# Graph attention with residual LayerNorm on one core: sharing the operand split of the unit behind a queued one among three engines

### What is the reference?

```python
y = jnp.linalg.norm(x, axis=-1, keepdims=True)
A = x @ x.T / (y @ y.T)
A = A * b
A = jnp.tanh(A / 8.0) * 8.0
A = jnp.exp(A) * A_shape              # A_shape is the adjacency matrix
A = A / jnp.sum(A, axis=-1, keepdims=True)
x_new = (A @ x) @ W.T + bias
return layernorm(x + x_new)           # x: (4096, 128) fp32, adj: (4096, 4096) fp32
```

### Which lines change?

In a unit that follows a queued one, ScalarE makes the first half of DH instead of GpSimd. In those of them up to unit 28, VectorE also makes the second half of DL, and GpSimd makes the second half of DH and the first half of DL. In a queued unit, ScalarE's copy of the second half of DH moves from the middle of the next unit's exponentials to the end of the unit's own work, and GpSimd's second low pass of tile X (low_queued) moves behind its second low pass of tile D. Where a queued unit is followed by a diagonal one and a turned one, the low sum and the addition of its tile X come a unit later. The bias, mean and centring steps of the residual (BIAS, MEAN, CENTRE) go to other units. The arithmetic is the same.

```diff
--- before.py
+++ after.py
@@ -139,7 +139,8 @@
         s_mX = sem("s_mX")
         s_HDP = sem("s_HDP")
         s_HDA = sem("s_HDA")
-        s_LD = sem("s_LD")
+        s_LDP = sem("s_LDP")
+        s_LDV = sem("s_LDV")
         s_PT = sem("s_PT")
         s_HX = sem("s_HX")
         s_XSH = sem("s_XSH")
@@ -182,12 +183,17 @@
         for g, (a, k) in enumerate(places):
             t = Unit()
             t.g, t.a, t.k = g, a, k
+            t.late = False
             t.pair = k < a
             t.split = a >= 2 and (a, k) != places[-1]
             t.d = sum(o.split for o in units)
-            t.highA = g in QUEUED
-            t.dA = sum(o.highA for o in units)
+            t.follows = t.split and g - 1 in QUEUED and g not in QUEUED
+            t.highA = (1,) if g in QUEUED else (0,) if t.follows else ()
+            t.dA = sum(len(o.highA) for o in units)
             t.dP = 2 * t.d - t.dA
+            t.lowV = t.follows and g <= 28
+            t.lV = sum(o.lowV for o in units)
+            t.lP = 2 * t.d - t.lV
             t.q = sum(o.pair for o in units)
             t.queued = g in QUEUED
             t.m = sum(o.queued for o in units)
@@ -200,6 +206,8 @@
             t.tileX = tiles + 1
             tiles += 2 if t.pair else 1
             units.append(t)
+        for last, diagonal, first in zip(units, units[1:], units[2:]):
+            last.late = last.pair and not diagonal.pair and first.turned and first.split
         UNITS = len(units)
         STEPS = UNITS + 3
 
@@ -219,7 +227,7 @@
         last_add = {}
         for g in range(STEPS):
             p2, p3 = unit(g - 2), unit(g - 3)
-            if p3 is not None and p3.pair:
+            if p3 is not None and p3.pair and not p3.late:
                 p3.addX = adds
                 last_add[p3.k] = adds
                 adds += 1
@@ -227,6 +235,10 @@
                 p2.addD = adds
                 last_add[p2.a] = adds
                 adds += 1
+            if p3 is not None and p3.late:
+                p3.addX = adds
+                last_add[p3.k] = adds
+                adds += 1
 
         def previous_pair(t):
             return [o for o in units if o.pair and o.q == t.q - 1][0]
@@ -245,9 +257,9 @@
         FIRST = 2
         ROOTS = 3
         LATER = 5
-        BIAS = [7, 10, 11, 14, 15, 18, 21, 22]
-        MEAN = [9, 11, 13, 15, 17, 20, 22, 24]
-        CENTRE = [10, 14, 15, 18, 21, 22, 25, 25]
+        BIAS = [7, 9, 10, 14, 15, 18, 21, 23]
+        MEAN = [9, 12, 14, 15, 18, 20, 23, 25]
+        CENTRE = [10, 14, 15, 18, 20, 21, 25, 27]
         ORDER = [0, 1, 2, 3, 4, 5, 7, 6]
         LAST = UNITS - NB - 1
         FINISH = {LAST + 3 + n: n for n in range(6)}
@@ -280,7 +292,9 @@
                 if n >= RING:
                     for o in units:
                         if o.tileD == n - RING and o.split:
-                            sp.wait_ge(s_LD, 2 * o.d + 2)
+                            sp.wait_ge(s_LDP, o.lP + (1 if o.lowV else 2))
+                            if o.lowV:
+                                sp.wait_ge(s_LDV, o.lV + 1)
                         elif o.tileD == n - RING:
                             sp.wait_ge(s_aggD, o.g + 1)
                         if o.turned and o.tileX == n - RING:
@@ -413,21 +427,28 @@
             def parts_D(t):
                 if t.d >= 2:
                     pool.wait_ge(s_aggD, t.g - 1)
+                if t.lowV:
+                    pool.wait_ge(s_mD, 2 * t.g + 2)
+                    nc.gpsimd.tensor_copy(DH[t.d % 2][:, 2:C, :], M[slot(t.tileD)][:, 2:C, :]).then_inc(s_HDP, 1)
+                    pool.wait_ge(s_HDA, t.dA + 1)
+                    nc.gpsimd.tensor_tensor(DL[t.d % 2][:, 0:2, :], M[slot(t.tileD)][:, 0:2, :],
+                                            DH[t.d % 2][:, 0:2, :], ALU.subtract).then_inc(s_LDP, 1)
+                    return
                 for h in range(2):
                     part = slice(2 * h, 2 * h + 2)
-                    if t.queued and h == 1:
-                        low_queued(t, 1)
-                    if h == 0 or not t.highA:
+                    if h not in t.highA:
                         pool.wait_ge(s_mD, 2 * t.g + h + 1)
                         nc.gpsimd.tensor_copy(DH[t.d % 2][:, part, :], M[slot(t.tileD)][:, part, :]).then_inc(s_HDP, 1)
                     if t.queued and h == 0:
                         low_queued(t, 0)
-                    if h == 1 and t.highA:
+                    if h in t.highA:
                         pool.wait_ge(s_HDA, t.dA + 1)
                     else:
-                        pool.wait_ge(s_HDP, t.dP + h + 1)
+                        pool.wait_ge(s_HDP, t.dP + (h if not t.highA else 0) + 1)
                     nc.gpsimd.tensor_tensor(DL[t.d % 2][:, part, :], M[slot(t.tileD)][:, part, :],
-                                            DH[t.d % 2][:, part, :], ALU.subtract).then_inc(s_LD, 1)
+                                            DH[t.d % 2][:, part, :], ALU.subtract).then_inc(s_LDP, 1)
+                    if t.queued and h == 1:
+                        low_queued(t, 1)
 
             for J in range(LATER, NB):
                 sums_of_squares(J)
@@ -539,11 +560,11 @@
                 act.wait_ge(s_mX, 2 * t.q + h + 1)
                 nc.scalar.activation(XSH[:, part, :], M[slot(t.tileX)][:, part, :], ACT.Copy).then_inc(s_XSH, 1)
 
-            def high_D(t):
-                part = slice(2, C)
+            def high_D(t, h):
+                part = slice(2 * h, 2 * h + 2)
                 if t.d >= 2:
                     act.wait_ge(s_aggD, t.g - 1)
-                act.wait_ge(s_mD, 2 * t.g + 2)
+                act.wait_ge(s_mD, 2 * t.g + h + 1)
                 nc.scalar.activation(DH[t.d % 2][:, part, :], M[slot(t.tileD)][:, part, :], ACT.Copy).then_inc(s_HDA, 1)
 
             def mean(J):
@@ -573,16 +594,17 @@
                 for h in range(2):
                     if g not in FINISH or h == 0:
                         exponentials(t, h)
-                    if h == 0 and p1 is not None and p1.queued:
-                        high_D(p1)
                     if g in FINISH and h == 0:
                         exponentials(t, 1)
+                    if t.follows and h == 1:
+                        high_D(t, 0)
                     if t.queued and h == 1:
                         high_queued(t, 0)
                     if p1 is not None and p1.turned:
                         high_X(p1, h)
                     if t.queued and h == 1:
                         high_queued(t, 1)
+                        high_D(t, 1)
                     if g in PREP and g > 1 and h == 0:
                         J = PREP[g]
                         operand(J, TZ[:, 0, :])
@@ -793,6 +815,14 @@
                     nc.vector.tensor_tensor(XL[t.q % 2][:, k, :], TZ[:, k % 2, :], XH[t.q % 2][:, k, :],
                                             ALU.subtract).then_inc(s_LX, 1)
 
+            def low_D(t):
+                dve.wait_ge(s_HDP, t.dP + 1)
+                if t.d >= 2:
+                    dve.wait_ge(s_aggD, t.g - 1)
+                dve.wait_ge(s_mD, 2 * t.g + 2)
+                nc.vector.tensor_tensor(DL[t.d % 2][:, 2:C, :], M[slot(t.tileD)][:, 2:C, :], DH[t.d % 2][:, 2:C, :],
+                                        ALU.subtract).then_inc(s_LDV, 1)
+
             def add_X(t):
                 part = flat(acc[:, block_of(t.k), :])
                 dve.wait_ge(s_aggX, t.q + 1)
@@ -831,7 +861,7 @@
 
             for g in range(STEPS):
                 t, p1, p2, p3 = unit(g), unit(g - 1), unit(g - 2), unit(g - 3)
-                if p3 is not None and p3.pair and g < UNITS:
+                if p3 is not None and p3.pair and not p3.late and g < UNITS:
                     add_X(p3)
                 if g == UNITS:
                     reciprocal_of_std(slice(0, C * LATE), 1)
@@ -850,6 +880,8 @@
                         add_X(p2)
                     if g in FINISH and h == 0 and t.pair:
                         masked_X(t, 1)
+                    if p3 is not None and p3.late and h == 1:
+                        add_X(p3)
                     if p1 is not None and p1.turned:
                         low_X(p1, h)
                     if g in PREP and g > 1 and h == 0:
@@ -857,6 +889,8 @@
                         value_low(PREP[g], by_chunk(TZ[:, 1, :]))
                     if g == 0 and h == 0:
                         sums_of_squares(3)
+                if t is not None and t.lowV:
+                    low_D(t)
                 if g == 0:
                     largest_weight()
                     sums_of_squares(4)
@@ -988,18 +1022,20 @@
                     pe.wait_ge(s_acc, previous_close(t).addD + 1)
                 for c in range(C):
                     m = C * t.k + c
-                    if c == 2 and t.highA:
+                    if c % 2 == 0 and c // 2 in t.highA:
                         pe.wait_ge(s_HDA, t.dA + 1)
                     elif c % 2 == 0:
```

(14 more changed lines are left out.)

### What did one profiled run look like?

How to read it: one execution, slowest core, us unless ns; L and a number is a source line. 1 busy time by engine, 2 the same in 40 slices (tenths; PEclk the granted TensorE clock), 3 DMA queues, 4 the chain that set the end, 5 groups by cost and what they waited for, 6 DMA issues and landing times.

```text
span 335.2 us, 4809 instructions
## 1 busy us (share of the span) xinstructions
PE 319.0 (95%) x1646; PEld 170.0 (51%) x1646; DVE 246.1 (73%) x363; ACT 255.5 (76%) x428; POOL 278.4 (83%) x200
## 2 busy tenths in 40 slices
PE   6899999999999999999999999989999999999994
PEld 5555544555455445544555554444545455464564
DVE  4999985679567685579777477686868678687776
ACT  6877696678867979678968759776869669788595
POOL 2551369978999999999999999999998969879745
PEclk9999999999999999999999999999999999999999
DMA  6999946976696499968499888869999997924006
GB/s 190 409 414 416 419 205 123 380 282 252 117 383 252 79 303 320 306 281 330 108 305 331 225 364 290 208 269 248 397 205 372 248 363 234 305 38 87 2 2 250
DMA packets 63480, 86.43 MB, mean 258 GB/s; under 512 B 51552, under 2 KB 52320, under 8 KB 55264
## 3 DMA queue, kind: packets, MB, share of 16 engines
q1 hardware_dynamic: 63312, 86.06, 79.1%
q10 hardware_dynamic: 144, 0.07, 0.1%
HBM read 71.43 MB, written 2.10 MB: 219 GB/s over the span
## 4 chain that ended last, share of the span: by engine, by line
PE 61%; ACT 11%; POOL 10%; DVE 7%; issue 4%; DMA 3%; SPq 2%; DVEq 0%
PE S L946 17%; PE accX L1022 6%; PE accX L1021 6%; PE accX L1032 6%; PE accD L1003 6%; PE accD L995 6%; PE accD L997 5%; PE TZ L968 5%; POOL DL L429 4%; ACT S L523 4%; POOL XSL L410 3%; DMA M<-in_adj 3%; DVE M L787 3%; ACT S L525 2%; ACT XH L532 2%
## 5 line engine op out<-in xcount | busy, mean ns | idle before, releaser
L429 POOL TENSOR_TENSOR DL<-M,DH 128x1024 f16<-128x1024 f32 x64 | 136.5, 2132 | 5.9 <-ACT DH L547 2.7
L523 ACT ACTIVATE S<-S,scale 128x1024 f32<-128x1024 f32 x72 | 78.4, 1089 | 52.5 <-PE S L946 51.7
L778 DVE SCALAR_TENSOR_TENSOR M<-S,M 128x1024 f32<-128x1024 f32 x56 | 68.4, 1221 | 51.0 <-ACT S L525 50.9
L787 DVE SCALAR_TENSOR_TENSOR M<-S,M 128x1024 f32<-128x1024 f32 x72 | 87.6, 1216 | 15.9 <-ACT S L525 15.1
L525 ACT ACTIVATE S<-S 128x1024 f32<-128x1024 f32 x72 | 72.6, 1008 | 2.3
L422 POOL CAST DH<-M 128x1024 f16<-128x1024 f32 x52 | 53.9, 1037 | 16.7 <-DVE M L787 16.6
L946 PE MATMUL S<-xhi 128*128 128x512 f16 x140 | 53.2, 380 | 3.3 <-DVE M L787 3.1
L410 POOL TENSOR_TENSOR XSL<-M,XSH 128x1024 f16<-128x1024 f32 x24 | 51.3, 2136 | 5.2 <-ACT XSH L540 5.0
L946 PE MATMUL S<-xlo,xhi 128*128 128x512 f16 x140 | 53.1, 379 | 0.0
L946 PE MATMUL S<-xhi,xlo 128*128 128x512 f16 x140 | 53.1, 379 | 0.0
L995 PE MATMUL accD<-DH,vH 128*128 128x512 f16 x128 | 48.5, 379 | 1.4 <-POOL DH L422 1.4
(11 more groups left out here) (128 smaller groups left out, 353.7 us busy)
## 6 DMA issues: line engine op xcount, KB each, us to landing
M<-in_adj SPq DMA_DIRECT2D x64, 1024.0 KB, 7.6
xrow<-in_x SPq DMA_DIRECT2D x8, 256.0 KB, 7.9
xT<-in_xt SPq DMA_DIRECT2D x8, 256.0 KB, 8.4
out<-xrow SPq DMA_DIRECT2D x7, 256.0 KB, 2.1
XH<-XSH SPq DMA_TRANSPOSE x12, 4.8
XL<-XSL SPq DMA_TRANSPOSE x12, 4.4
out<-xrow SPq DMA_DIRECT2D x3, 64.0 KB, 1.9
wrow<-in_wt SPq DMA_DIRECT2D x1, 64.0 KB, 3.6
```

The costliest lines, as they stand in the source:

```text
L429: nc.gpsimd.tensor_tensor(DL[t.d % 2][:, part, :], M[slot(t.tileD)][:, part, :], DH[t.d % 2][:, part, :], ALU.subtract).then_inc(s_LD, 1)
L523: nc.scalar.activation(half, half, ACT.Tanh, scale=scale[:, :]).then_inc(s_tanh, 1)
L778: nc.vector.scalar_tensor_tensor(tile, S[:, part, :], PSCALE, tile, ALU.mult, ALU.mult) \
L787: nc.vector.scalar_tensor_tensor(tile, S[:, part, :], PSCALE, tile, ALU.mult, ALU.mult) \
```

### What were the times without the change?

| what | value |
|---|---|
| time, median of 3 | 337.62 us |
| the profiled execution's own time | 336.96 us |
| its span, first to last instruction | 335.2 us |
| busy: TensorE (PE) | 319.0 us, 95% |
| busy: GpSimd (POOL) | 278.4 us, 83% |
| busy: ScalarE (ACT) | 255.5 us, 76% |
| busy: VectorE (DVE) | 246.1 us, 73% |
| chain that ended last, by engine | PE 61%, ACT 11%, POOL 10%, DVE 7%, issue 4% |
| mean of an ACT copy of half a tile (L540) | 1056 ns |
| idle time of PE before L946, released by DVE's mask L787 | 3.1 us in 9 waits |
| granted clock of TensorE | 0.998 |

### What happened to the run time?

Slower: a run takes 2.2% more time than it did.

The changed kernel takes 345.05 us (median, 343.06 to 346.72) against 337.65 us before: the ratio is 1.0218, with a 95% interval of 1.0163 to 1.0273. The execution whose profile is shown here took 343.06 us.

The account below looks back on a forecast made before the run. TensorE was taken to bound the kernel. Gains of 2.8 us (GpSimd waits), 1 us (masks) and perhaps 0.7 us (lateness), against about 1 us of new waits, gave 3.5 us less: 334.1 us, 331.3 to 337.3 us with 8 chances in 10.

Parts of the forecast that it names:

- TensorE bounds the kernel and only its idle time can be won: TensorE is busy in 319.0 of 335.2 us, work unchanged; its idle time between 20 and 320 us is 7.4 us.
- The waits on GpSimd's high and low parts, 2.8 us, go: TensorE's direct waits for GpSimd's high and low parts, 1.4 us each, disappear: 2.8 us won.
- ScalarE's copy moved out from between two exponentials wins about 1 us: Of TensorE's 3.1 us of waits for VectorE's masks, partly due to ScalarE's lateness, about a third goes: 1 us.
- the whole sum: Waits on GpSimd 2.8 us, masks 1 us, understated lateness perhaps 0.7 us, against about 1 us new waits: 3.5 us less.
- VectorE's subtraction costs about 1.3 us: VectorE's added subtraction takes an estimated 1.3 us, twice the half-width one of 0.68 us less its overhead.
- About 1 us of new waits for ScalarE and VectorE: The work added to ScalarE and VectorE, both idle a quarter of the time, costs about 1 us of new waits.
- The strongest way to the other side: VectorE's low pass waits for GpSimd's copy, delaying masks and cosines some 0.3 us in about nine units: 339.5 us; slower 0.11.

### Why the forecast of a faster kernel was wrong

**The main cause.** VectorE's new subtraction of half a tile (DL = M - DH; SBUF, the memory of the tiles, holds both operands) ran at the same time as GpSimd's subtraction of the other half, and stood still until that one ended. It took 3.13 us in each of nine units; with GpSimd made to wait for it, and nothing else changed, it took 1.23 us, and the kernel 331.66 us instead of 345.05 us. The nine collisions thus cost 13.4 us, while the rest of the change wins: with the subtraction left to GpSimd the kernel took 330.94 us, 6.8 us less than the 337.69 us of before beside it. That both engines read the same tile is not needed for it: GpSimd's centring steps read other data and were held up as well, five of eight behind VectorE's pass, at 2.02 us where the other three took 1.04 to 1.05 us.

The Trainium skill has this collision in "SBUF — State Buffer", section "Who interferes with whom": a VectorE instruction with two SBUF inputs contends with a GpSimd instruction that reads SBUF, and the later of the two to issue is blocked until the other is through. The trace agrees, both ways round: VectorE's pass ended 1.08 us after GpSimd's subtraction, though it had started 0.08 us after it; and GpSimd's centring steps, when issued behind VectorE's pass, took 2.02 us and not 1.04 us.

Point by point:

- *TensorE bounds the kernel and only its idle time can be won.* This held. TensorE was busy for 317.5 to 319.0 us in the kernel before, in the changed one and in both kernels without the collision; what changed is its idle time.
- *The waits on GpSimd's high and low parts, 2.8 us, go.* They went. GpSimd's busy time fell from 278.4 to 254.5 us, and no wait of TensorE for it was left between 20 us and the end.
- *ScalarE's copy moved out from between two exponentials wins about 1 us of the waits for VectorE's masks.* No run took this apart. With the low pass left to GpSimd the waits for masks behind 20 us came to 1.6 us, against 2.3 us before. All parts but VectorE's low pass won 6.8 us together, where the whole sum had come to 3.5 us. Part of what the sum left out is the 1.8 us of waits ahead of the turned chunks of tile X, which went as well. The new places of the sums and residual steps matter too: with them put back, beside the collision, the kernel was 5.5 us slower than the whole change.
- *VectorE's subtraction costs about 1.3 us.* This is the step that failed. The estimate doubled the 0.68 us of a half-width subtraction, and alone the pass does take 1.23 us. But the row behind the estimate, XL = TZ - XH, reads one of its inputs from PSUM, the memory that TensorE's matmuls write, and its mean stays at 0.68 us with GpSimd busy all around it. The new subtraction reads both from SBUF, and the change also placed it right where GpSimd starts its own: both begin when GpSimd's copy of the second half of DH ends, VectorE's by its semaphore and GpSimd's as the next in its order. The estimate was of the pass alone; the collision, 1.9 us more in each of nine units, was in no term of the sum. No run changed the operands alone.
- *About 1 us of new waits for ScalarE and VectorE.* The new waits on VectorE were the result. They came through what stands behind the pass in VectorE's order: the masks that release the cosines, the additions that free the accumulators, and the low parts of X that free TZ. TensorE's waits for these came to 14.2 us, where its waits for VectorE and GpSimd in the kernel before had been 7.7 us. Idle times understate lateness here too, since matmul records overlap; the 13.4 us is the number to go by.
- *The strongest way to the other side: VectorE waits in order for GpSimd's copy and holds up the next masks by 0.3 us in about nine units, 339.5 us.* The place was right, the size and the reason were not, and no wait of TensorE for a transposed tile shows. The wait for the copy was 1.33 us in the mean, but it stayed as long with the collision gone, when the kernel was fast; it was the collision behind it, with 1.9 us of standing still, that cost 13.4 us, 1.5 us for each unit.

The measured median holds a second, smaller term. One wait of 2.52 us, for an accumulator that VectorE empties behind its low pass, is followed in some executions by a lower clock of TensorE: in one of 344.72 us the granted clock fell to 0.50 for about 3 us, 1.7 us of lost work, and in one of 343.06 us with the same wait it did not. Three of the four timed executions, 344.83 to 346.72 us, have a mean clock of 0.992 or 0.993, like that one of 344.72 us (0.993), but where it fell in them is not on record. Between two executions of nearly the same mean clock, 343.06 us (0.998) and 331.60 us with GpSimd made to wait (0.999), the collisions cost 11.5 us of the 13.4 us.

### What carries over to other kernels?

Price an elementwise step by a row with the same kinds of operands: here a subtraction with one input in PSUM gave the wrong price for one with both in SBUF, once GpSimd was at work. When a tile's halves are shared between VectorE and GpSimd, look at whether the two halves can begin at the same event; one more wait that puts them one behind the other made this kernel 13.4 us faster. And a relief for the engine with the least slack can be worth less than the lateness that it brings to an engine that frees others' buffers, as VectorE does here.

### What did the runs show of the hardware?

- A blocked instruction is shown as a long one, not as idle time: VectorE's pass reads 3130 to 3144 ns in nine of nine cases, and 1225 to 1226 ns when GpSimd waits for it. A duration far above that of the same shape is worth a look at what the other engine does in those microseconds.
- The block lasted for the rest of the other's run: VectorE's pass began 2.05 us before GpSimd's subtraction of 2.13 us ended, and ended 1.08 us after it. GpSimd's pass itself was not slowed (2123 to 2151 ns in the collision).
- TensorE's granted clock can fall to 0.50 behind a wait of 2.52 us between two records, and stay at 1.00 behind the same wait in another execution. With the low pass left to GpSimd it fell to 0.50 behind a wait of 2.00 us in the start, and was back at 1.00 at 22 us.
